# Moving the moments, the common root and the quantisation's maxima within the last batch's slots

### What is the reference?

```python
xn = _layernorm(x)                          # x: (4, 512, 128)
h0 = _ln(xn, g1, b1)
attn = _swa(h0, ...)                        # 16 heads of 8, window of 128 keys
ssm  = _linattn(h0, ...)                    # linear attention in chunks of 128
x1 = xn + (attn @ Wp + ssm @ Wo_s + biases) @ Wo + bo
y  = x1 + gelu(_ln(x1, gm, bm) @ W1 + b1m) @ W2 + b2m
# fake_quant_fp8: one amax over the whole tensor, scale = 448 / amax, round to e4m3, divide
ffn = fake_quant_fp8(xn) @ fake_quant_fp8(weight).T + bias
out = x + y + ffn
```

### What does the change do?

With B = 4, NT = 14, NTILE = 56 and MIX_AT = 19: the four maxima of `xn` go from slots 34 to 37 to slots 43 to 46, and what follows them (`turn_amax`, `am1`, `spread_amax`, `amb` with the scales) from slots 38 to 41 to 47 to 50. The weight is quantised in slot 52 instead of 50. The tokens of batches 0 to 2 are quantised in slots 55, 56 and 57 instead of 52, 53 and 55, and those of batch 3 in the tail instead of slot 56. The moments of batches 0, 1 and 2, all in slot 48 before, are taken in slots 42, 47 and 48. Variances and the first guess of the root stay in slot 49, but the three rounds, in slots 49, 50 and 51 before, are all in slot 51, behind unit 13's `normalise`. `hn` of batch 0 is made by VectorE in slot 51 (ScalarE in slot 52 before), of batch 1 by ScalarE in slot 55 (54 before), of batch 2 by ScalarE in the tail (slot 55 before). The order of the tail's first steps changes with them.

```diff
-    AMAX_AT = (B - 2) * NT + 6
-    QUANT_W_AT = NTILE - 6
-    QUANT_AT = [NTILE - 4, NTILE - 3, NTILE - 1, NTILE]
-    STATS_AT = (B - 2) * NT + MIX_AT + 1
-    NORM_AT = [NTILE - 4, NTILE - 2, NTILE - 1]
+    AMAX_AT = (B - 1) * NT + 1
+    QUANT_W_AT = NTILE - 4
+    QUANT_AT = [NTILE - 1, NTILE, NTILE + 1]
+    STATS_AT = [(B - 1) * NT, (B - 1) * NT + 5, (B - 2) * NT + MIX_AT + 1]
+    ROOT_AT = NTILE - 5
+    NORM_AT = [ROOT_AT, NTILE - 1]
...
@@ TensorE
-                for b in range(B - 1):
+                for b in range(2):
                     if s == NORM_AT[b] + 1:
                         turn_hidden_in(b)
...
-            feed(0)
             expand(1, 0)
             to_tokens(B * N - 1)
             contract(0, 0)
             contract(0, 1)
+            feed(0)
             expand(1, 1)
             to_columns(B * N - 1)
+            turn_hidden_in(2)
+            contract(1, 0)
             turn_quantised(1)
-            contract(1, 0)
             mix(B - 1)
...
@@ ScalarE
-                if s == QUANT_AT[0] + 3:
-                    quantised_turned(0)
-                for b in range(B - 1):
-                    if s == NORM_AT[b]:
-                        norm_hidden(b)
-                    if b < 2 and s == NORM_AT[b] + 2:
+                if s == NORM_AT[1]:
+                    norm_hidden(1)
+                for b in range(2):
+                    if s == NORM_AT[b] + 2:
                         columns_in(b)
             gelus(0, 0)
             save_acc(B * N - 1)
-            columns_in(2)
+            quantised_turned(0)
             gelus(0, 1)
+            norm_hidden(2)
             gelus(1, 0)
             save_columns(B * N - 1)
+            columns_in(2)
             quantised_turned(1)
...
@@ VectorE
-                if s == STATS_AT:
-                    wait_misc_drained(dve, ("mix", B - 2))
-                    stats(x1_all, 0, (B - 1) * N, False)
-                if s == STATS_AT + 1:
+                for b in range(B - 1):
+                    if s == STATS_AT[b]:
+                        wait_misc_drained(dve, ("mix", b))
+                        stats(x1_all, b * N, (b + 1) * N, False)
+                if s == ROOT_AT - 2:
                     step(variances(tokens, 1))
-                if STATS_AT + 1 <= s < STATS_AT + 4:
-                    inverse_root(tokens, 1, s == STATS_AT + 1, 1)
-                if s == STATS_AT + 3:
+                    inverse_root(tokens, 1, True, 0)
+                if s == ROOT_AT:
+                    inverse_root(tokens, 1, False)
+                    norm_tokens(0)
                     dve.wait_ge(xn_ready, B - 1)
                     nc.vector.scalar_tensor_tensor(out=shift[:, 0, tokens], ...)
...
-                for b in range(B):
+                for b in range(B - 1):
                     if s == QUANT_AT[b]:
                         quantise_tokens(b)
             last = slice((B - 1) * N, B * N)
+            normalise(B * N - 1)
             feed_out(0)
-            normalise(B * N - 1)
+            quantise_tokens(3)
             finish(0)
```

### Where does the old version spend its time?

The page is one execution under the profiler, slowest core; times in us unless marked ns, Lnnn a source line. Parts: engine busy times, 40 slices in busy tenths (PEclk is TensorE's granted clock), DMA queues, the critical chain, the costliest instruction groups (busy, mean ns, idle before and its releaser), DMA issues.

```text
span 269.2 us, 8418 instructions
## 1 busy us (share of the span) xinstructions
PE 224.2 (83%) x3237; PEld 153.0 (57%) x3241; DVE 184.2 (68%) x827; ACT 175.3 (65%) x304; POOL 156.1 (58%) x203
## 2 busy tenths in 40 slices
PE   4996777988789868987987898599789297999994
PEld 4753343555567545755754575376557165579754
DVE  7858995759966374796647479958667997732532
ACT  5387357989657867975776787456777369753530
POOL 8052405778687767468787645768666647430053
PEclk9999799999979999997999999689999959999999
DMA  5637543350362035004304400440000500001012
GB/s 150 173 100 194 148 133 89 102 140 4 94 166 67 12 103 140 4 26 130 88 15 110 114 21 15 108 123 2 6 5 2 160 2 0 2 4 39 0 39 80
DMA packets 26258, 19.56 MB, mean 73 GB/s; under 512 B 4453, under 2 KB 26090, under 8 KB 26218
## 3 DMA queue, kind: packets, MB, share of 16 engines
q1 hardware_dynamic: 24770, 18.88, 25.6%
q10 hardware_dynamic: 1448, 0.14, 0.4%
HBM read 3.42 MB, written 1.05 MB: 17 GB/s over the span
## 4 chain that ended last, share of the span: by engine, by line
PE 49%; DVE 24%; ACT 17%; issue 7%; DMA 1%; ACTq 0%; DVEq 0%
DVE masked_s L1436 8%; ACT pe_ring L1086 6%; PE acc L489 6%; PE acc L646 5%; PE sc L627 5%; PE sc L449 4%; PE acc L504 4%; PE sc L468 4%; PE sc L431 2%; PE misc L362 2%; PE misc L525 2%; PE misc L388 2%; ACT pl_ring L1093 2%; PE acc L516 2%; PE misc L532 2%
## 5 line engine op out<-in xcount | busy, mean ns | idle before, releaser
L1436 DVE CUSTOM_DVE_ANT_0 masked_s<-sc,mask_band 128x192 bf16<-128x192 f32 x192 | 56.9, 352 | 27.2 <-PE sc L431 26.6
L1086 ACT ACTIVATE pe_ring<-sc 128x1024 f32<-128x1024 f32 x56 | 57.5, 1027 | 13.6 <-PE sc L449 13.2
L938 POOL TENSOR_SCALAR_AFFINE_SELECT pe_ring<-pe_ring 128x512 f32<-128x512 f32 x48 | 31.2, 649 | 38.1 <-ACT pe_ring L1086 37.9
L946 POOL TENSOR_SCALAR_AFFINE_SELECT pl_ring<-pl_ring 128x1024 f32<-128x1024 f32 x32 | 35.3, 1104 | 12.0 <-ACT pl_ring L1093 11.9
L1093 ACT ACTIVATE pl_ring<-sc 128x1024 f32<-128x1024 f32 x32 | 32.8, 1024 | 14.3 <-PE sc L468 14.2
L489 PE MATMUL acc<-pe_ring,v 128*32 128x128 f32 x896 | 38.3, 291 | 0.0
L940 POOL TENSOR_SCALAR_AFFINE_SELECT pe_ring<-pe_ring 128x512 f32<-128x512 f32 x48 | 31.8, 662 | 0.0
L489 PEld LDWEIGHTS acc<-pe_ring,v 128*32 128x32 f32 x896 | 22.2, 113 | 8.4 <-issue 1.9
L449 PE MATMUL sc<-stack 64*128 64x128 bf16 x448 | 23.5, 227 | 3.0 <-DVE maxc L1436 3.0
L449 PEld LDWEIGHTS sc<-stack 64*128 64x128 bf16 x448 | 13.5, 97 | 17.8 <-issue 16.5
L504 PE MATMUL acc<-pl_ring,v 128*32 128x128 f32 x512 | 22.1, 296 | 0.0
(11 more groups left out here) (195 smaller groups left out, 467.7 us busy)
## 6 DMA issues: line engine op xcount, KB each, us to landing
stack<-parts SPq DMA_DIRECT2D x96, 128.0 KB, 2.5
stack<-zeros SPq DMA_DIRECT2D x11, 128.0 KB, 2.8
rest<-L_attn_x SPq DMA_DIRECT2D x4, 256.0 KB, 4.0
out<-phi_q SPq DMA_DIRECT2D x4, 256.0 KB, 2.3
xn_all<-L_attn_x SPq DMA_DIRECT2D x3, 256.0 KB, 4.6
w<-L_attn_W SPq DMA_DIRECT2D x2, 256.0 KB, 3.1
xn_all<-L_attn_x SPq DMA_DIRECT2D x4, 64.0 KB, 1.9
stack<-c_cols SPq DMA_DIRECT2D x16, 16.0 KB
```

Source lines behind the costliest of these rows:

```text
L938: pool.affine_select(out=prev, in_=prev, pattern=[[0, 4], [-1, C]], compare_op=ALU.is_gt, fill=0.0, base=0, channel_multiplier=1)
L946: pool.affine_select(out=p, in_=p, pattern=[[0, 8], [1, C]], compare_op=ALU.is_ge, fill=0.0, base=0, channel_multiplier=-1).then_inc(lin_m ...
L1086: nc.scalar.activation(dst, src, ACT.Exp).then_inc(sc_free(use), 1)
L1436: ins = nc.vector.tensor_tensor_reduce(out=masked_s[:, g % 2, o:o + w], in0=sc_of(use)[:, o:o + w], in1=mask, scale=1.0, scalar=2 * NEG, o ...
```

### How fast was the old version?

| | |
|---|---|
| time, median of 3 runs | 270.07 us (268.72 to 270.75) |
| profiled execution, its own time | 270.87 us |
| its span | 269.2 us |
| PE / DVE / ACT / POOL busy | 83% / 68% / 65% / 58% |
| chain that ended last | PE 49%, DVE 24%, ACT 17%, issue 7% |

### Faster or slower?

Faster: a run takes 1.3% less time than it did.

| | before | after |
|---|---|---|
| time, median (range) | 269.68 us (268.72 to 270.75) | 266.37 us (266.29 to 266.69) |
| ratio, 95% interval | | 0.9866 [0.9833, 0.9899] |
| profiled execution: span | 269.2 us | 264.6 us |

The change takes 1.3% off. In a later comparison, with six runs of the same changed kernel, the ratio was 0.9823 [0.9785, 0.9860]; one of the eleven runs of the kernel before beside them, 274.16 us, fell in a slower state and is left out of the ratios.

The account below looks back on a forecast made before the run. From slot 48 VectorE's list was taken to hold up TensorE before unit 13's division, with half clock after; the tail is TensorE's own work. Gain 4 + 2 + 1 - 0.5 = 6.5 us, giving 263.6 us (260.3 to 267.8).

Parts of the forecast that it names:

- faster by over 1%: For the whole kernel's time: chance 0.87, against 0.09 for within 1% and 0.04 for slower.
- Slots 42 to 47 have idle time on VectorE: In slots 42 to 47, which take the maxima and moments, VectorE has idle time; no cost was counted.
- Unit 13 turned back 4 us earlier: At slot 51's wait for VectorE: unit 13 turned back at about 212 instead of 215.96, a gain of 4 us.
- The variances and the first guess: On VectorE's list ahead of unit 13's division: these stay there and take 1 to 2.3 us.
- The root and batch 0's tokens cost about 0.5 us in slot 52: In slot 52: the root and batch 0's tokens, on VectorE, cost about 0.5 us, subtracted from the gain.
- The clock probably stays up: After unit 13's wait, 2 us instead of 6, TensorE's clock stays up: up to 2.8 us more, 2 counted.
- ScalarE's two waits: TensorE's waits of 1.27 and 0.83 us for ScalarE: hidden tokens moved to VectorE and the tail give back 1 us.

### Why was the prediction right in its range, and where its sum missed?

The forecast was 263.6 us (260.3 to 267.8), faster by over 1% as the likeliest case. 266.37 us was measured, and the ratio 0.9866: faster, inside the range, with about half of the gain in the sum.

**The main cause.** TensorE was held up at two places by VectorE's list, which VectorE works in order, and the change eased both. (A slot is one step of the loop, one tile of attention scores.) In slots 37 and 38 TensorE waited 2.48 and 0.45 us behind a list that also had the quantisation's maxima to take; with them moved it waited 1.05 and 0.70 us, the half clock behind it was shorter, and slots 32 to 41 fell from 35.04 to 31.87 us. In slot 51 it waited 5.93 us for unit 13's division, and then worked at half clock for 5.6 us; after the change that wait is gone, one of 3.43 us stands in slot 52 with 3.4 us of half clock behind it, and slots 51 to 55 fell from 18.20 to 14.04 us. Against these 7.3 us stand 2.5 us that slots 41 to 51 became longer and 0.4 us in the tail, which makes 4.4 us in the traces; the medians say 3.3 us. Both easings are real: with the maxima's move alone in the old kernel the ratio was 0.9862 [0.9799, 0.9924], with everything but that move 0.9896 [0.9842, 0.9950], with both 0.9866 and, in a second comparison, 0.9823. Whether the two gains add these intervals don't decide.

**"Slots 42 to 47 have idle time on VectorE" failed.** The maxima there were to be free. Slots 41 to 51 took 27.27 us instead of 24.73, 2.54 us more, and with the maxima put back alone they returned exactly to 24.73 us; the moments placed there cost nothing. The idle time was real, but VectorE works in order: a maximum of 0.68 us stood right ahead of unit 12's division, on the chain (0.73 us of waiting for TensorE), the transpose of the maxima had to wait for a PSUM buffer that VectorE frees with the mix (0.76 us) and their spreading for VectorE (0.31 us), and the two products take 0.38 us each. Idle time of an engine is free only for what lands in it behind the work that others wait for.

**The slots the maxima left were not in the sum.** It began at slot 48 and left out the 3.17 us won at slots 32 to 41. This and the previous miss nearly cancel, by luck: by slot 51 the kernel was ahead by 0.6 us.

**Unit 13 turned back 4 us earlier: right in mechanism, too small.** It was turned at 209.28 instead of 215.96 us, 6.7 us earlier; 0.9 us of that was the lead already there when slot 51 began, so 5.8 us were won at this wait. The variances and the first guess, counted as 1 to 2.3 us, took 0.6. And only two of the three rounds had stood ahead of the division, where the forecast took all three out of its way; the third came behind it already.

**"The root and batch 0's tokens cost about 0.5 us in slot 52" is the step that failed most.** TensorE waited 3.43 us there, and slot 52 took 3.15 us more than before. The list from slot 48's row maxima to what TensorE waits for took 12.0 us, against 11.9 us before: eight moments and the quantised weight left it, but the third round, the tokens, the last reduction of the maxima (`am1`) and the scales came into it. The gain here is the slot of work that TensorE and ScalarE now do ahead of it. Leaving two of the three rounds out took another 2.2 us off (262.96 against 265.17 us side by side), so the list still sets the pace there.

**The 0.5 us had no room for slow small operations.** VectorE's operations on 128x12 elements take 0.17 us when nothing holds them up; five of those in the rounds took 0.53 to 1.01 us, 3.2 us together for what five times 0.17 would make 0.85. The last section shows why.

**"The clock probably stays up" failed; its 2 us came only in part.** After the 3.43 us TensorE again ran at a granted clock of 0.57 from 214 to 218 us. Its half clock lasted 3.4 us instead of 5.6; half of the difference, 1.1 us, is an estimate of what that gave back. With the rounds spread over three slots, about the same idle time (3.76 us) came in three pieces, the clock stayed at 1.00, and slots 41 to 55 took 1.1 us less; the ratio was 0.9765 [0.9721, 0.9809]. The Trainium skill, "TensorE: Matmul & The Clock Gate", section "What's actually happening", says that the throttled clock is the default and activity releases it; the trace agrees in that half clock (0.57) follows the idle 3.43 us.

**ScalarE's two waits: 1 us back, right.** They were 1.27 and 0.83 us, the second in the tail; 0.26 us is left in slots 52 to 55, and a new one of 0.73 us stands in the tail, behind the first GELU, which now follows batch 1's columns: 2.10 us became 0.99. The tail, from slot 55 on, took 0.42 us more where none was forecast.

**What stays open.** What the moments in pieces bring alone: slots 41 to 55 were 1.7 us slower with all of them in one slot, and the times showed nothing. What the later places of the quantised weight and tokens bring alone was not tried, nor were the hidden tokens' new engine and the tail's new order. That the maxima's transpose would be free one slot earlier was not tried, and neither was another order of GpSimd's masks.

### What carries over to other kernels?

Work moved off an engine's busy stretch into its idle one isn't free: look for what follows it in program order there, and for the buffer that its hand-over needs. When a wait that sets the pace is eased, sum the whole list ahead of the next wait on that engine: here it was as long as before, and only its waiter had moved. Several short waits with work between them can be cheaper than one long one of the same sum, as the clock stayed up in one such case here; in another it did not, as the last section shows, so look at the granted clock.

### What did the runs show of the hardware?

Many small VectorE operations end with GpSimd's. The masks on GpSimd in the changed kernel, in the stretch of the rounds:

```profile
209.41 0.63 POOL L940 TENSOR_SCALAR_AFFINE_SELECT pe_ring<-pe_ring 128x512 f32<-128x512 f32 x1 [0.22 <-ACT pe_ring L1088]
209.99 0.63 POOL L942 TENSOR_SCALAR_AFFINE_SELECT pe_ring<-pe_ring 128x512 f32<-128x512 f32 x1
210.58 1.09 POOL L948 TENSOR_SCALAR_AFFINE_SELECT pl_ring<-pl_ring 128x1024 f32<-128x1024 f32 x1
211.63 0.63 POOL L940 TENSOR_SCALAR_AFFINE_SELECT pe_ring<-pe_ring 128x512 f32<-128x512 f32 x1
212.21 0.63 POOL L942 TENSOR_SCALAR_AFFINE_SELECT pe_ring<-pe_ring 128x512 f32<-128x512 f32 x1
```

They end at 210.04, 210.62, 211.67, 212.26 and 212.84 us. VectorE's five long operations end at 210.06, 210.65, 211.70, 212.28 and 212.86 us, each 0.02 to 0.03 us behind one of them; the next, at 212.90 with GpSimd idle, takes 0.17 us. The kernel before shows the same pairs (operations of 1.09 us from 209.35 and 1.00 us from 211.66, with masks that end at 210.42 and 212.64 us), so a chain of small VectorE operations advances there at GpSimd's pace, one for each mask. This is also why leaving out two of the three rounds, 3.2 us in all, brought only 1.5 us at the wait: the tokens' operations met the masks instead. The Trainium skill, "SBUF — State Buffer", section "Who interferes with whom", says that a VectorE instruction with two inputs in SBUF contends with a GpSimd instruction that reads SBUF, and of VectorE's 2-port modes, which `tensor_scalar` can enter, that whoever issues first has the port pair that the two engines share for the whole instruction and the other "fully blocks". These ends agree: the five have two inputs in SBUF, while a reciprocal of 128x2 elements, with one, took its 0.17 us at 207.61 under a mask that ran from 207.51 to 208.15 us. The DMA share is also high there (0.73 from 209 to 214 us), but it isn't the cause: with the maxima moved alone in the old kernel GpSimd had no mask from 206.89 to 210.56 us, and the small operations from 206.95 to 208.75 us took 0.16 to 0.17 us each, at a DMA share of 1.04.

The same idle time doesn't always cost the clock: with one round in place of three, 1.93 us in one wait was followed by a granted clock of 0.58 from 214 to 218 us; with the rounds spread over three slots, waits of 1.01, 0.75 and 2.00 us were followed by 1.00. Two pieces did not keep it up: with all moments in one slot, waits of 2.48 and 1.89 us were followed by 0.57 from 210 to 214 us and 0.70 from 218 to 222 us. The length of a wait alone doesn't foretell it. And the low clock wanders: in the kernels that took 31.8 to 31.9 us for slots 32 to 41 it fell sometimes on slot 32 (5.2 us instead of 3.8) and sometimes on slot 38 (3.9 instead of 2.6), with the same sum.
